# The start of a fused attention and mixture-of-experts kernel: preparation moved into the attention's block, and the first batch's work reordered

**Profile.** How to read it: one execution, slowest core, us unless ns; L and a number is a source line. 1 busy time by engine, 2 the same in 40 slices (tenths; PEclk the granted TensorE clock), 3 DMA queues, 4 the chain that set the end, 5 groups by cost and what they waited for, 6 DMA issues and landing times. The chain is left out here.

```text
span 1331.1 us, 21593 instructions
## 1 busy us (share of the span) xinstructions
PE 1003.5 (75%) x8303; PEld 603.4 (45%) x8303; DVE 784.3 (59%) x2238; ACT 564.2 (42%) x1017; POOL 333.9 (25%) x194
## 2 busy tenths in 40 slices
PE   2596979979889889898798899928998988604600
PEld 0385844444444444444444444514666666503600
DVE  2281747676775777675767788024676654510287
ACT  0220025456444556354564455714665555301122
POOL 1351001660014630216600110021110000068174
PEclk8797979989999989999999999968999998656955
DMA  4939791027570059150175600053103000173534
GB/s 139 338 129 250 178 138 43 1 73 112 58 119 31 1 131 109 54 96 1 73 111 58 116 2 3 2 145 122 31 18 143 1 1 1 23 142 116 169 114 125
DMA packets 95367, 117.08 MB, mean 88 GB/s; under 512 B 11727, under 2 KB 73000, under 8 KB 95137
## 3 DMA queue, kind: packets, MB, share of 16 engines
q1 hardware_dynamic: 85760, 103.32, 35.5%
q0 software_dynamic: 3072, 6.07, 1.6%
q10 hardware_dynamic: 6432, 6.30, 1.5%
HBM read 81.92 MB, written 35.68 MB: 88 GB/s over the span
## 5 line engine op out<-in xcount | busy, mean ns | idle before, releaser
L895 ACT ACTIVATE pt<-st_ps 128x1024 f32<-128x1024 f32 (+3 forms) x384 | 295.9, 809 | 228.4 <-PE st_ps L692 219.7
L992 DVE CUSTOM_DVE_ANT_0 junk<-bank_ps,tri 128x128 bf16<-128x128 f32 (+3 forms) x512 | 245.2, 487 | 108.3 <-PE bank_ps L666 81.4
L666 PE MATMUL bank_ps<-ks,qs 96*128 96x512 bf16 (+3 forms) x619 | 202.4, 334 | 69.4 <-DVE mp L996 35.7
L996 DVE TENSOR_REDUCE mp<-bank_ps 128x1 f32<-128x512 f32 x256 | 176.6, 690 | 81.1 <-PE bank_ps L666 69.3
L692 PE MATMUL st_ps<-qs,ks 99*128 99x512 bf16 (+3 forms) x768 | 202.8, 331 | 0.9 <-ACT pt L895 0.7
L708 PE MATMUL o_ps<-pt,vp 128*17 128x256 f32 (+3 forms) x3072 | 186.6, 334 | 0.1
L666 PEld LDWEIGHTS bank_ps<-ks,qs 96*128 96x128 bf16 x619 | 65.5, 106 | 174.7 <-DVE mp L996 76.0
L690 PE MATMUL st_ps<-after,ident 128*128 128x128 bf16 x512 | 104.6, 225 | 11.5 <-ACT pt L895 10.6
L708 PEld LDWEIGHTS o_ps<-pt,vp 128*17 128x17 f32 x3072 | 69.3, 98 | 73.0 <-issue 35.3
L564 POOL TENSOR_TENSOR xn<-xn,sw 128x512 f32<-128x512 f32 x16 | 20.2, 1265 | 300.6 <-DVEq L1038 300.6
L692 PEld LDWEIGHTS st_ps<-qs,ks 99*128 99x128 bf16 x768 | 75.3, 100 | 41.2 <-ACT pt L895 2.6
(11 more groups left out here) (219 smaller groups left out, 1760.4 us busy)
## 6 DMA issues: line engine op xcount, KB each, us to landing
qk_scratch<-part SPq DMA_DIRECT2D x16, 768.0 KB, 3.8
qs<-qk_scratch SPq DMA_DIRECT2D x96, 128.0 KB, 9.4
ks<-qk_scratch SPq DMA_DIRECT2D x96, 128.0 KB, 9.6
xn<-in_x SPq DMA_DIRECT2D x6, 1024.0 KB, 6.5
pt<-in_w_t SPq DMA_DIRECT2D x5, 1024.0 KB, 14.0
xb<-in_x SPq DMA_DIRECT2D x4, 1024.0 KB, 10.9
x<-xn SPq DMA_DIRECT2D x4, 1024.0 KB, 5.4
b_x<-x SPq DMA_DIRECT2D x32, 128.0 KB, 2.7
```

The costliest lines, as they stand in the source:

```text
L666: last = nc.tensor.matmul(bank, queries, ks[g][0:SROWS, j, k0:k0 + keys], start=True, stop=True)
L895: nc.scalar.activation(pt[:, s % PT_BUFS, 2 * h:2 * h + 2, off:HALF], st_ps[:, h, :, off:HALF], ACT.Exp, scale=DH ** -0.5).then_inc(exp_do ...
L992: ins = nc.vector.tensor_tensor_reduce(out=junk[:, turn % 2, 0:keys], in0=bank_ps[:, turn % 2, 0:keys], in1=tri[:, HALF - keys:HALF], scal ...
L996: ins = nc.vector.tensor_reduce(mp[:, row, 1:2], bank_ps[:, turn % 2, 0:keys], AX.X, ALU.max)
```

**Starting point.**

| | before |
|---|---|
| time, median of 3 runs | 1338.27 us (1337.97 to 1342.16) |
| profiled execution | 1332.88 us, span 1331.1 us |
| mean granted clock of TensorE | 0.895 of full speed |
| busy PE / PEld / DVE / ACT / POOL | 1003.5 / 603.4 / 784.3 / 564.2 / 333.9 us |
| packets / bytes by DMA | 95367 / 117.08 MB |

**Reference program.**

```python
mod = (silu(c) @ wmod).reshape(4, 6, 1, -1)
sa, ca, ga, sb, cb, gb = (mod[:, n] for n in range(6))
ga = (2 * (ga >= 0) - 1) * maximum(abs(ga), 0.25)            # gb likewise
h = layernorm(x) * (1 + ca) + sa
x = x + ga * attention(h)                # q, k rotated; softmax over earlier keys; W_o, b_o
h = layernorm(x) * (1 + cb) + sb
x = x + gb * encoder_layer(h)            # its own attention, then the experts:
    # y = (disp @ w1 + b1) @ w2 + b2 = disp @ (w1 @ w2) + (b1 @ w2 + b2), for the expert of each token
```

**Change tried.** The preparation's work moves into the attention's block: the modulation's columns come first, its rows after the projections, and all first loads are issued together. In batch 0 the slots run in the order 0, 2, 1, 3 (q and k of the first heads, then of the others), each half after half, and operands of group 0 are read after the first two. The folds of experts 0 and 1 stand around the projection of v, the other six run beside the 64 chunks. A bias product, before one column for each of 128 pieces, is now eight products of 256 columns for each expert, with eight rows of output each, in four column tiles of `o_ps`; `b1` is laid out with zeros for that. The store of `b12` is issued from the first round, and VectorE adds the four tiles. A helper tile of the split maxima, `mres`, moves to PSUM.

```diff
@@ prepare() is deleted and its call; the block of attention() now holds its work
...
-FIRST_TURNS = {("project", n): n for n in range(PROJECT)}
+FIRST_SLOTS = (0, 2, 1, 3)
+FIRST_PROJECT = [*range(TRANSPOSES), *(TRANSPOSES + SLOTS * half + s for s in FIRST_SLOTS for half in range(2)),
+                 *range(TRANSPOSES + QK_USES, PROJECT)]
+FIRST_TURNS = {("project", n): turn for turn, n in enumerate(FIRST_PROJECT)}
...
-        b1, b12c, b12 = sb("b1", [P, E * FC]), sb("b12c", [P, E * KC]), sb("b12_sb", [E * KC, P])
+        b12 = sb("b12_sb", [E, D])
+        cs, sil = sb("p_c", [P, KC, B]), sb("p_silu", [P, KC, B])
+        wm = part[:].bitcast(F32).rearrange("p s n t -> p (s n t)")[:, 0:KC * 6 * D].rearrange("p (c n) -> p c n", c=KC)
+        vp_flat = vp[:].rearrange("p t h d -> p (t h d)")
+        rows = vp_flat[0:B, 0:6 * D].rearrange("b (s d) -> b s d", s=6)
+        sign = vp_flat[0:B, 6 * D:8 * D].rearrange("b (s d) -> b s d", s=2)
+        mag = junk[0:B, :, :].bitcast(F32)
...
+        mres = misc_ps[0:J * NT, P:2 * P]
+        rows_ps = [misc_ps[COLUMNS * n:COLUMNS * n + B, :] for n in range(3)]
+        cols_ps = misc_ps[:, 0:2 * KC * B].rearrange("p (n c b) -> p n c b", n=2, c=KC)
+        b12_ps = [o_ps[COLUMNS * n:COLUMNS * n + E, 0:D] for n in range(P // COLUMNS)]
@@ sync
...
+            sp.dma_start(cs[:], ins["c_t"].rearrange("(c p) b -> p c b", p=P)).then_inc(cond_in, 16)
             sp.dma_start(xb[:], xv[:, 0, :, :]).then_inc(x_in, 16)
-            for dst, src in ((wqk, "wqk"), (wv, "wv"), (wo, "wo")):
+            sp.dma_start(wm, ins["wmod"].rearrange("(c p) n -> p c n", p=P)).then_inc(mod_in, 16)
+            sp.dma_start(ident[:], ins["ident"]).then_inc(w_first, 16)
+            sp.dma_start(wqk[:], ins["wqk"].rearrange("(c p) n -> p c n", p=P)).then_inc(w_first, 16)
+            sp.dma_start(bqk[:], ins["bqk"]).then_inc(w_first, 16)
+            for dst, src in ((sin, "sin"), (cos, "cos")):
+                sp.dma_start(dst[:], ins[src]).then_inc(c_in, 16)
+            for dst, src in ((wv, "wv"), (wo, "wo")):
                 sp.dma_start(dst[:], ins[src].rearrange("(c p) n -> p c n", p=P)).then_inc(w_in, 16)
-            sp.dma_start(bqk[:], ins["bqk"]).then_inc(w_in, 16)
             for dst, src in ((bv, "bv"), (bo, "bo")):
                 sp.dma_start(dst[:], ins[src].partition_broadcast(P)).then_inc(w_in, 16)
-            for dst, src in ((ident[:], "ident"), (tri[:], "tri"), (after, "after")):
+            for dst, src in ((tri[:], "tri"), (after, "after")):
                 sp.dma_start(dst, ins[src]).then_inc(w_in, 16)
+            sp.dma_start(b1.rearrange("p e c r -> p (e c r)"), ins["b1_t"]).then_inc(w_in, 16)
+            sp.dma_start(b12[:], ins["b2"]).then_inc(w_in, 16)
...
+            for e in range(3):
+                expert_weights(e)
             bank_moved(sp, r, ("project", TRANSPOSES - 2))
             bank_moved(sp, r, ("project", TRANSPOSES - 1))
             sp.dma_start(x_more[0], xv[:, 1, :, :]).then_inc(more_x_in[0], 16)
-            sp.wait_ge(roped, SLOTS + 2 * FREE)
+            parts_to_scratch(FIRST_SLOTS[:2])
+            operands(0)
+            expert_weights(3)
+            parts_to_scratch(FIRST_SLOTS[2:])
+            sp.sem_inc(part_free, 1)
             sp.dma_start(x_more[1], xv[:, 2, :, :]).then_inc(more_x_in[1], 16)
-            parts_to_scratch(r)
-            sp.wait_ge(stats_read, NT)
-            sp.dma_start(x_more[0], xv[:, 3, :, :]).then_inc(more_x_in[0], 16)
-            operands(0)
             folded(0)
             expert_weights(4)
+            sp.wait_ge(rows_ready, 2)
+            for n, row in enumerate((2, 5, 4, 3)):
+                sp.dma_start(hold["mod_rows"][n], rows[:, row, :]).then_inc(rows_out, 16)
             folded(1)
             expert_weights(5)
+            sp.wait_ge(stats_read, 2 * NT)
+            sp.dma_start(x_more[0], xv[:, 3, :, :]).then_inc(more_x_in[0], 16)
             folded(2)
             expert_weights(6)
             folded(3)
             operands(1)
+            minus_max_rows(0)
             folded(4)
             expert_weights(7)
             folded(6)
-            minus_max_rows(0)
             operands(2)
             folded(7)
+            sp.wait_ge(rows_out, 16 * 4)
@@ gpsimd
...
             r = Round(0, first=True)
-            for s in range(SLOTS):
-                times_sine(r, s)
-            for s in range(SLOTS):
-                third_part(r, s)
+            first_times_sine(r, 0)
+            first_times_sine(r, 1)
+            pool.wait_ge(w_in, 16 * 8)
+            nc.gpsimd.tensor_copy(ident16[:], ident[:]).then_inc(init16, 1)
+            nc.gpsimd.tensor_copy(after16[:], after).then_inc(init16, 1)
+            first_third_part(0)
+            first_times_sine(r, 2)
+            first_third_part(1)
+            first_times_sine(r, 3)
+            first_third_part(2)
+            first_third_part(3)
+            pool.wait_ge(rows_out, 16 * 4)
+            nc.gpsimd.memset(vp[:, :, :, DH:DH + 1], 1.0).then_inc(init, 1)
+            pool.wait_ge(init, G + 1)
             move_v(r)
@@ tensor
...
-            pe.wait_ge(w_in, 16 * 11)
-            pe.wait_ge(o_zero, 1)
+            def modulation_columns():
+                pe.wait_ge(cond_step, SILU)
+                pe.wait_ge(mod_in, 16)
+                for n in range(2):
+                    for m in range(KC):
+                        for k in range(KC):
+                            last = nc.tensor.matmul(cols_ps[:, n, m, :], wm[:, k, n * D + m * P:n * D + (m + 1) * P],
+                                                    sil[:, k, :], start=(k == 0), stop=(k == KC - 1))
+                last.then_inc(mod_cols, 1)
+
+            def modulation_rows():
+                pe.wait_ge(mod_cols, 3)
+                for k in range(KC):
+                    for n in range(3):
+                        last = nc.tensor.matmul(rows_ps[n], sil[:, k, :], wm[:, k, n * HALF:(n + 1) * HALF],
+                                                start=(k == 0), stop=(k == KC - 1))
+                last.then_inc(mod_rows, 1)
...
-                column = e * KC + m
-                bias = nc.tensor.matmul(o_ps[:, column:column + 1], w2[n][:, f, m * P:(m + 1) * P],
-                                        b1[:, e * FC + f:e * FC + f + 1], start=(f == 0), stop=(f == FC - 1))
                 if (m, f) == (KC - 1, FC - 1):
                     product.then_inc(w12_full, 1)
+                    for k in range(FC):
+                        bias = nc.tensor.matmul(b12_ps[k % 4], b1[:, e, k, :], w2[n][:, k, :],
+                                                start=(e == 0 and k < 4), stop=(e == E - 1 and k >= 4), skip_group_check=True)
                     bias.then_inc(fold_free, 1)
...
+                    pe.wait_ge(b12_ready, 1)
...
+            modulation_columns()
+            pe.wait_ge(w_first, 16 * 3)
+            for n in FIRST_PROJECT[:TRANSPOSES + QK_USES]:
+                project(r, n)
+            modulation_rows()
+            pe.wait_ge(w_in, 16 * 8)
+            pe.wait_ge(o_zero, 1)
             pieces = [(m, f) for m in range(KC) for f in range(FC)]
-            for n in range(TRANSPOSES):
+            for piece in pieces:
+                fold(0, *piece)
+            for n in FIRST_PROJECT[TRANSPOSES + QK_USES:]:
                 project(r, n)
-            for n in range(TRANSPOSES, PROJECT):
-                project(r, n)
-            for e in range(4):
-                for piece in pieces:
-                    fold(e, *piece)
-
-            for i in range(CHUNKS + EARLY):
+            for piece in pieces:
+                fold(1, *piece)
+            pe.wait_ge(rows_ready, 1)
+            for i in range((E - 2) * len(pieces)):
                 if i == CHUNKS:
                     transpose_maxima(r, 0)
-                score_chunk(r, (G, i) if i < CHUNKS else (G + 1, i - CHUNKS))
-                fold(4 + i // len(pieces), *pieces[i % len(pieces)])
-            pe.wait_ge(misc_read, 1 + FREE)
-            pe.wait_ge(b12_step, COPIED)
-            nc.tensor.transpose(misc_ps[0:E * KC, 0:P], b12c[:], ident[:]).then_inc(b12_step, 1)
-            pe.wait_ge(b12_step, ADDED)
+                if i < CHUNKS + EARLY:
+                    score_chunk(r, (G, i) if i < CHUNKS else (G + 1, i - CHUNKS))
+                fold(2 + i // len(pieces), *pieces[i % len(pieces)])
             pe.wait_ge(w12_read, E)
@@ scalar
...
             r = Round(0, first=True)
-            for n in range(TRANSPOSES + QK_USES):
+            act.wait_ge(cond_in, 16)
+            nc.scalar.activation(sil[:], cs[:], ACT.Exp, scale=-1.0).then_inc(cond_step, 1)
+            act.wait_ge(first_std, VAR)
+            nc.scalar.activation(mean_rstd1[:, 0:NT, 1], mean_rstd1[:, 0:NT, 1], ACT.Sqrt).then_inc(first_std, 1)
+            act.wait_ge(mod_cols, 3)
+            act.wait_ge(w_first, 16 * 3)
+            for n in FIRST_PROJECT[:TRANSPOSES + QK_USES]:
```

(220 more changed lines are left out.)

33 lines of the change are left out of this document (17 added, 16 removed).

**Effect.** Change in run time: -3.9%.

The changed kernel took 1285.11 us (median of four runs, 1284.36 to 1292.2), the kernel before 1339.27 us beside it: ratio 0.9611, 95% interval 0.9585 to 0.9636, so 49 to 56 us less. The profiled execution after took 1284.93 us, its span is 1283.1 us; that of before, 1332.88 us, lay some 6 us under its own median, so the two spans differ by only 48.0 us. The granted clock rose from 0.895 to 0.911 of full speed over the span.

A forecast was written before the change was run, and what follows sets the result against it. The prediction took the way from the start to batch 0's first exponential, at 190.03 us, as the bound. Transposes near 18, first chunk 66, chunks 48, pieces 16 and operands 4 gave about 136: 54 us off, 1284 us, range 1268 to 1302.

The forecast's parts named there:

- its whole gain of 54 us: Start to first exponential of batch 0: 54 us off, with the rounds behind keeping their length.
- All loads start at once and the transposes begin near 18 us: Start: x and wmod land within 11 us, first transposes begin near 18 instead of 47, 28 us off the path.
- Heads needed first, sent out after two of the four slots of q and k, bring the first chunk to 66 us: Start: first score chunk at 66 us, once two folds, v and the rotation have run; before, 120.61.
- Bias products in column tiles save 20 us of TensorE, but the chunks come to be held by VectorE: Expert folds: eight wide products about 0.9 us per expert instead of 3.4; VectorE's 0.69 us reductions then hold the chunks.
- The 0.40 us that the forecast read for a product: Fold products on TensorE: 0.40 us each, read from the profile before; 96 of them run beside the 64 chunks.
- the last 32 pieces: Fold pieces behind the chunks, before the first exponential: some 16 us.
- 64 chunks in 48 us: Score chunks from 66 us: VectorE needs some 7.4 us for twelve, with two sets of statistics between, 48 us in all.
- Late operands, about 4 us: Before the first exponential: waiting for late operands adds about 4 us.
- The rival of the forecast: SyncE's one queue: stores, operands and weights wait for each other, chunks start as late as before, 1345 us; slower 0.02.
- The first exponential near 136 us: Batch 0: first exponential near 136 instead of 190.03 us, the bias row's store wait gone, 54 us off the start.
- The rounds behind keep their length: Rounds after the first exponential: nothing there is changed in size, so no gain or loss.

**Why the total was right, and where its steps were not.**

The forecast was 1284 us (1268 to 1302), the measured time 1285.11 us: ratio 0.9611 (0.9585 to 0.9636) to the 1339.27 us before. **The main cause is the start: the first exponential of batch 0 comes at 152.6 instead of 190.0 us. The rest comes from the rounds behind it, 678.3 instead of 689.5 us, because VectorE's split of the maxima no longer runs into GpSimd.** The forecast had its whole gain of 54 us in the start. There it was 16.6 us too high, and the rounds brought 11.2 us that it did not count. The traced executions differ by 48.0 us and the medians by 54.2: some 6 us of the measured gain stand in no trace, because the traced execution of the kernel before was that much shorter than its median. So the near hit of the number was luck.

- *All loads start at once and the transposes begin near 18 us.* Right: 17.72 us instead of 46.60. With the loads held until the modulation's columns were made, and one wait for all of them ahead of the normalisation, the transposes began at 30.4 us, the first exponential came 11.0 us later and the kernel took 1301.4 us (0.9705 of before, 0.9649 to 0.9761). That is 12.7 of the 28.9 us. The other 16.2 are what that run leaves in place, and the traces say where they lie. The first of the attention's own loads was issued at 26.05 us before, behind the modulation's rows and the start of a second block, and at 15.71 in that run: 10.3 us. From there to the normalisation's first copy it took 15.5 instead of 13.0. This copy took 3.44 instead of 0.17, beside a memset of GpSimd that ended within 0.05 us of it. No run put those back alone.
- *Heads needed first, sent out after two of the four slots of q and k, bring the first chunk to 66 us.* Right in the mechanism and nearly in size: 68.3 us instead of 120.6. With the operands read only after all four slots the first chunk came at 83.7 us, TensorE sat idle for 16.0 us before it, and the kernel took 1298.2 us (0.9702, 0.9655 to 0.9750). Of the 15.4 us, 8.2 reached the first exponential.
- *Bias products in column tiles save 20 us of TensorE, but the chunks come to be held by VectorE.* An expert's eight wide products took 1.05 us, against 0.9 forecast. With single columns put back the last experts took 10.5 instead of 8.1 us each, so the saving of 2.4 us an expert, some 19 for eight, was well sized. But the first exponential came only 8.5 us later; the kernel took 1297.3 us (0.9692, 0.9667 to 0.9717). What lay ahead of the wait for group 1's operands was absorbed: the 48 chunks took 41.0 us instead of 40.0, the wait shrank by 3.4 us, and the first chunk of group 1 came 0.3 us later. Only the last three experts counted in full. The 0.40 us that the forecast read for a product is the mean of one of its two records; a whole product takes 0.45 us where sixteen follow one another (7.17 us), and the last 32 pieces took 16.2 us as forecast.
- *64 chunks in 48 us.* Too short by some 5: 40.3 us for the first 48 and 12.4 for the other 16. Behind the wait between them TensorE's granted clock was 0.86 of full speed. In the 40.3 us TensorE was busy for 34.7 and VectorE for 32.3. TensorE waited 5.6 us for VectorE, both times behind statistics of a later batch, and VectorE 6.3 us for TensorE, so VectorE alone did not set this stretch.
- *Late operands, about 4 us.* This term was mis-sized most: the first chunk of group 1 waited 13.4 us. SyncE issued its operands from 98 to 108 us, behind loads whose issues had taken 2.3 to 3.0 us each, into a queue still full of weights. The DMA engines moved 354 GB/s from 94 to 104 us, while weights were landing, and 137 GB/s from 109 to 117, while the operands were. The operands' packets, some 2 KB, were larger than the weights' 1 KB, so small packets do not explain it; what does, no run shows. When those chunks were moved behind 32 more products the first exponential came 7.0 us earlier, and 4.8 us of waiting went over to the last expert's weights: the queue behind that transfer, and not it alone, sets this stretch. The rival of the forecast, transfers that wait for each other in SyncE's one queue, was real, but worth some 9 us more than counted and not the 54 that would have undone the gain.
- *The first exponential near 136 us* was therefore 16.6 us too early: 2.3 from the first chunk, 4.7 from the chunks, 9.4 from the operands, 0.2 from the rest.
- *The rounds behind keep their length.* Wrong, and the step that failed was the reading of the diff: it held that nothing behind the first exponential changes, and so put the move of the split maxima's helper tile from SBUF to PSUM at nothing. With the tile back in SBUF the rounds took 689.7 us again, with the first exponential unmoved at 152.0, and the kernel 1302.5 us (0.9736, 0.9714 to 0.9759). With the tile moved to PSUM in the kernel before, and with it only the order of its hand-overs, the rounds took 676.6 us and the kernel 1329.2 instead of 1338.7 us (0.9927, 0.9903 to 0.9952). Before the change the two instructions on this tile took 1.6 to 1.7 and 2.1 us instead of 0.28 each, in one split of each of three rounds: three times 3.26 is 9.8 of the 11.2 us. The remainder lies beside a lower clock: 0.69 to 0.83 of full speed in the 10 us from each of the three splits on, with the tile put back in SBUF, and 1.00 at the same places after the change.

The three undone parts of the start cost 11.0, 8.2 and 8.5 us at the first exponential, together 27.7 of 37.4; they share the same waits, so they need not add up, and the merging of the blocks by itself was not measured. The times of these three runs rose by 3.7 to 5.3 us more than their first exponentials, and the run with the tile back in SBUF is some 5 us longer than its rounds account for. The blocks behind the rounds, with the same instructions in all, took 451.6 to 456.3 us in the eight traces; what makes them vary stays open.

**What to carry to other kernels.**

A start is a chain of its own: move what the first consumer doesn't need behind it, let each consumer wait for its own tensor, and send the first group's operands as soon as they exist; but follow the gain to the last wait of the stretch, since 52 us of lead at the first chunk were 37 at the first exponential. Where one queue carries weights, scratch and operands, size the wait by what stands ahead in the queue, and by the rate that such a transfer showed in an earlier trace. And cost every line of a diff, a moved helper tile too: an instruction of 0.28 us took 2.1 where the place of its operands made it wait for a neighbour.

**What the runs showed of the hardware.**

- A VectorE instruction with its operands in SBUF waited out a GpSimd instruction: with the helper tile put back in SBUF, a cast of 32x128 took 1.71 us instead of 0.21 (its median in that kernel) and a subtraction 2.11 instead of 0.28, and each ended within 0.15 us of the GpSimd instruction beside it. With the tile in PSUM both took 0.28 us beside the same work. A copy of 128x16 at the start of the kernel before took 3.44 us instead of 0.17 and ended 0.04 us after a GpSimd memset. The Trainium skill, page "SBUF — State Buffer", section "Who interferes with whom", says that VectorE and GpSimd share a pair of ports, that a VectorE instruction with two SBUF inputs (beside a GpSimd instruction that reads SBUF), or a copy or cast in a two-port mode, blocks while a GpSimd instruction that was issued first holds the pair, and that one with at most one SBUF input outside these modes does not contend; the trace agrees in the times of the ends, and in the 0.28 us with the tile in PSUM.
- Eight bias products of 256 columns in four column tiles took 1.05 us. Sixteen full products of 256 columns took 7.17 us, so eight would take 3.6 (an estimate from that line of the timeline), a gain of 3.4 times. The Trainium skill, page "TensorEngine Tiling (Array Packing)", section "Theoretical Speedup", gives up to 4 times for a small dimension of at most 32; the trace agrees with that as a bound.
- A wait of TensorE cost clock behind it too: in the 13.4 us without a product the granted clock was 0.62 of full speed in the mean, and 0.86 in the 12.4 us of work behind it. In the kernel with group 1's early chunks moved, the two records of one product lasted 1.22 us behind a wait of 4.83 us, where they last 0.59 at full clock (2.4 GHz); that fits the lower level, 1.2 GHz.
